# The last feed iteration in an order of its own, with own buffers for the last x1 and row, and the phase 2 rows split ahead of w2

**Profile.** How to read it: one execution, slowest core, us unless ns; L and a number is a source line. 1 busy time by engine, 2 the same in 40 slices (tenths; PEclk the granted TensorE clock), 3 DMA queues, 4 the chain that set the end, 5 groups by cost and what they waited for, 6 DMA issues and landing times. The chain is left out here.

```text
span 2875.2 us, 38758 instructions
## 1 busy us (share of the span) xinstructions
PE 2365.2 (82%) x10912; PEld 1560.2 (54%) x10912; DVE 2420.4 (84%) x3330; ACT 1525.9 (53%) x2780; POOL 1862.5 (65%) x1527
## 2 busy tenths in 40 slices
PE   5768897979797979797979797979796777699997
PEld 2445454545454545454545454545454544588886
DVE  2999989899999999999999999999999972466564
ACT  4556464646464656464646464656564522555453
POOL 1796778686868696869686868696969632123232
PEclk8969898989898989898989898989898888899998
DMA  7110101010101010101010111111101010323220
GB/s 239 40 52 30 44 23 66 23 68 23 67 23 68 23 66 24 60 31 59 31 58 33 52 38 42 49 39 51 52 31 52 23 52 15 105 76 106 75 76 30
DMA packets 84910, 152.12 MB, mean 53 GB/s; under 512 B 8876, under 2 KB 60402, under 8 KB 84672
## 3 DMA queue, kind: packets, MB, share of 16 engines
q1 hardware_dynamic: 78528, 132.83, 14.0%
q0 software_dynamic: 6144, 16.56, 1.6%
HBM read 115.38 MB, written 34.34 MB: 52 GB/s over the span
## 5 line engine op out<-in xcount | busy, mean ns | idle before, releaser
L357 POOL TENSOR_TENSOR ub<-u,b_all 128x512 f32<-128x512 f32 x1024 | 1278.8, 1278 | 238.7 <-DVE h L717 206.3
L717 DVE TENSOR_TENSOR_SCAN h<-dA,carry,ub 128x512 f32<-128x512 f32 x1024 | 1302.4, 1274 | 48.9 <-ACT dA L501 25.9
L501 ACT ACTIVATE dA<-dt,A 128x512 f32<-128x512 f32 x1024 | 693.7, 687 | 533.2 <-DVE h L717 514.2
L838 PE MATMUL hB<-cst,h 128*128 128x128 f32 x4096 | 693.7, 306 | 326.8 <-DVE h L717 222.4
L838 PEld LDWEIGHTS hB<-cst,h 128*128 128x128 f32 x4096 | 518.4, 155 | 675.3 <-issue 352.6
L694 DVE SCALAR_TENSOR_TENSOR acc<-hB,c_tok,acc 128x512 f32<-128x512 f32 x960 | 698.9, 728 | 68.3 <-PE hB L838 65.1
L844 PE MATMUL aB<-z,w_dt_s 128*128 128x512 f32 x480 | 230.3, 602 | 23.5 <-ACT u L575 14.6
L1269 POOL DMA_INDIRECT out<-y,rows x64 | 73.2, 1144 | 263.6 <-DVE y L1233 249.0
L844 PE MATMUL pB<-hnT,w_fg_s 128*128 128x512 f32 (+1 forms) x384 | 209.1, 672 | 27.3 <-DVE gu L758 26.6
L844 PE MATMUL pB<-w_fd_s,gu 128*128 128x256 f32 (+1 forms) x768 | 199.9, 391 | 0.1
L844 PE MATMUL pB<-hnT,w_fu_s 128*128 128x512 f32 (+1 forms) x384 | 191.5, 623 | 0.0
(11 more groups left out here) (183 smaller groups left out, 3485.9 us busy)
## 6 DMA issues: line engine op xcount, KB each, us to landing
b_all<-b_scratch SPq DMA_DIRECT2D x128, 512.0 KB, 3.8
b_all<-in_w SPq DMA_DIRECT2D x16, 1024.0 KB, 7.3
slots_dram<-row SPq DMA_DIRECT2D x16, 520.0 KB, 7.3
rows<-slots_dram SPq DMA_DIRECT2D x16, 520.0 KB, 3.7
xa<-in_x SPq DMA_DIRECT2D x16, 512.0 KB, 3.8
xp<-in_x SPq DMA_DIRECT2D x16, 512.0 KB, 6.8
out<-xlT SPq DMA_DIRECT2D x16, 512.0 KB, 3.2
w_dt_s<-in_w_dt SPq DMA_DIRECT2D x1, 1024.0 KB, 6.9
```

The source lines that it names most:

```text
L357: pool.tensor_tensor(ub[n % 2][:, d, :], u[par][:, d, :], b_all[:, n % 8, :], ALU.mult).then_inc(s["ub_ready"], 1)
L501: act.activation(dA[dA_bank(k)][:, :], dt[par][:, db, :], ACT.Exp, scale=A[:, db, n:n + 1]).then_inc(s["da_ready"], 1)
L717: dve.tensor_tensor_scan(h[n % 2][:, db, :], dA[dA_bank(k)][:, :], ub[n % 2][:, db, :], carry[:, k:k + 1], ALU.mult, ALU.add).then_inc(s[" ...
L838: last = pe.matmul(to[:, k * rows:(k + 1) * rows], tile, ident[0:rows, 0:rows], start=True, stop=True, is_transpose=True)
```

**Starting point.**

| what | value |
|---|---|
| time, median of 3 | 2882.66 us (2882.28 to 2890.74) |
| the profiled execution | 2877.0 us, span 2875.2 us |
| PE, DVE, ACT, POOL busy | 82%, 84%, 53%, 65% |
| mean granted TensorE clock | 0.902 |
| iteration 16, first down product of chunk 14 | 2361.64 us |
| last PE work of iteration 16 ends, down products of chunk 15 begin | 2416.93 us |
| row of chunk 14: last sum starts, its normalization on ScalarE starts | 2373.90, 2378.93 us (that takes 2.07 us) |
| first load of rows in phase 2 | 2459.10 us |

**Computes.**

```python
# block 1, x: [4, 2048, 256]
h = rmsnorm(x, norm1_w)
z = (h @ in_proj_w.T) * sigmoid(h @ gate_proj_w.T)          # 512 wide
dt = softplus(z @ dt_w.T + dt_b)
Bm, Cm = split(z @ x_proj_w.T)                              # 16 states each
h_state = scan(exp(dt * A), (dt * z) * Bm)                  # along the sequence
y = sum_n(h_state * Cm) + z * Dp
x1 = x + y @ out_proj_w.T
hn = rmsnorm(x1, ffn_norm_w)
ff = (silu(hn @ ffn_gate_w.T) * (hn @ ffn_up_w.T)) @ ffn_down_w.T   # 704 wide
x = layernorm(x + x1 + ff)
# block 2: top-1 of 8 experts, C = 1024 slots each, in token order
gates = softmax(x @ wg); e = argmax(gates)
disp[slot] = x
eo = relu(disp @ w1 + b1) @ w2 + b2                         # 256 -> 1024 -> 256
out = layernorm(x + eo[slot] * gate_val)
```

**Patch.** Iteration 16 takes its steps from LAST_STEPS: the out products stand at steps 4 to 7, the down products of chunk 14 at 8 to 11 and 16 to 19, the x1 transposes at 14 and 15, and the sum, normalization and routing of chunk 14 at later steps. The rings of that iteration follow. The x1 and row of chunk 15 lie in memory of ub, which is free after the last scan, so that iteration 17 waits for the older scatter only at the slots; two waits are added that the reuse needs. In phase 2 ScalarE splits the first rows between w1 and w2. Left out of the diff: the places where x1 and row are replaced by x1_of(c) and row_of(c), and the lines `at = steps(i)`.

```diff
@@ -34,6 +34,12 @@
     dve_gate_up=(39, 45, 48, 51, 54, 58), dve_row=(12, 19), dve_r_stats=20, dve_r_aggr=20, dve_logits=45,
     dve_choice=50, dve_slot=58, pool_lost=(39, 44), pool_sum=(51, 56), pool_dt=(56, 57), pool_u=(56, 63), pool_x1x=42, pool_scatter=63,
     pool_a_rsqrt=24, pool_p_rsqrt=28, pool_r_rsqrt=25, pool_b_rsqrt=50, act_first_fold=5, act_save=3,
+)
+
+LAST_STEPS = dict(
+    STEPS, pe_out=(4, 5, 6, 7), pe_down=(8, 9, 10, 11, 16, 17, 18, 19), pe_x1T=(14, 15), pe_xlT=(46, 50), pe_logits=53, pe_counts=59,
+    dve_x1=(5, 7), dve_row=(18, 20), dve_r_stats=21, dve_r_aggr=21, act_p_ss=8, act_x1n=10, act_hnT=(14, 15), act_row=39, act_xlT=(47, 51),
+    act_probs=55, act_base=57, pool_p_rsqrt=9, pool_r_rsqrt=26, dve_logits=54, dve_choice=56, dve_slot=60,
 )
 
 
@@ -140,13 +146,28 @@
             carry = sb("carry", [P, NS * DB])
             acc = sb("acc", [P, NT, DI])
             xp = sb("xp", [P, NT, D])
-            x1 = sb("x1", [P, NT, D])
+            x1_ring = sb("x1", [P, NT, D])
+            x1_last = ub[0][:, 0:2, :].rearrange("p a (b d) -> p (a b) d", d=D)
+
+            def x1_of(c):
+
+                return x1_last if first(c, NCH - 1) else x1_ring
+
             hnT = sb("hnT", [P, KD, T])
             gu = sb("gu", [P, FB, T])
             yT = work[:, :, :]
             x1n = work[:, 0:2, :].rearrange("p a (b d) -> p (a b) d", d=D)
-            row = sb("row", [P, NT, ROW])
-            row_index = row[:, :, :].bitcast(U32)
+            row_ring = sb("row", [P, NT, ROW])
+            row_last = ub[1][:, 0:3, :].rearrange("p a t -> p (a t)")[:, 0:NT * ROW].rearrange("p (t c) -> p t c", c=ROW)
+
+            def row_of(c):
+
+                return row_last if first(c, NCH - 1) else row_ring
+
+            def row_index(c):
+
+                return row_of(c).bitcast(U32) if first(c, NCH - 1) else row_ring[:, :, :].bitcast(U32)
+
             xlT = sb("xlT", [P, KD, T])
             base_out = xlT[:, :, :].rearrange("p a (b d) -> p (a b) d", d=D)
 
@@ -215,6 +236,10 @@
 
             at = STEPS
 
+            def steps(i):
+
+                return LAST_STEPS if first(i, NCH) else STEPS
+
 
 
             def in_order(*jobs):
@@ -226,16 +251,19 @@
                 (at["pe_bc"][0], "bc", "project"), *((at["pe_dt"][2 * d], f"dt{d}", "project") for d in range(DB)),
                 (at["pe_bcT"], "bcT", "project"), *((at["pe_xlT"][j], f"xlT{j}", "route") for j in range(2)),
                 (at["pe_logits"], "logits", "route"), (at["pe_counts"], "counts", "route"))
-            P_RING = [in_order((b, f"acc{b}", "feed"), (b + 2, f"acc{b + 2}", "feed"), (at["pe_down"][4 * b], f"down{b}", "route"),
+            def p_rings(at):
+                return [in_order((b, f"acc{b}", "feed"), (b + 2, f"acc{b + 2}", "feed"), (at["pe_down"][4 * b], f"down{b}", "route"),
                                (at["pe_out"][2 * b], f"out{b}", "feed"), (at["pe_x1T"][b], f"x1T{b}", "feed"),
                                *((at["pe_gate_up"][2 * f + b], f"{('gate', 'up')[b]}{f}", "feed") for f in range(FB))) for b in range(2)]
+
+            P_RING, LAST_P_RING = p_rings(STEPS), p_rings(LAST_STEPS)
 
             def before(ring, i, job=None):
 
                 if not isinstance(i, int):
                     return i * len(ring) + (before(ring, 2, job) - 2 * len(ring))
                 n = sum(on(stage, j) for j in range(-2, i) for _, stage in ring)
-                for name, stage in ring:
+                for name, stage in LAST_P_RING[P_RING.index(ring)] if first(i, NCH) and ring in P_RING else ring:
                     if name == job or job is None:
                         break
...
@@ -386,10 +414,13 @@
                     pool.wait_ge(s["b_vv"], 3 * c + 2)
                     pool.sem_inc(passed_pool, 1)
                     pool.tensor_scalar(vv["b"][:, :], vv["b"][:, :], 1.0, LN_EPS, ALU.mult, ALU.add).then_inc(s["b_vv"], 1)
+                    if first(c, NCH - 1):
+                        pool.wait_ge(s["base_ready"], NCH - 1)
                     pool.wait_ge(s["b_vv"], 3 * c + 3)
                     pool.tensor_tensor(rs["b"][:, :], vv["b"][:, :], inv_sqrt[:, :], ALU.pow).then_inc(s["b_rs"], 1)
 
                 def side(i, par, n):
+                    at = steps(i)
                     if on("norm", i) and n == at["pool_a_rsqrt"]:
                         rsqrt(ss["a"][:, :], 1.0 / D, RMS_EPS, "a", "a_ss", "a_vv", "a_rs", i + 2)
                         if first(i, -1):
@@ -424,21 +455,21 @@
                         if n == at["pool_x1x"]:
                             pool.wait_ge(s["xp_loaded"], 16 * (c + 1))
                             pool.wait_ge(s["x1n_ready"], c + 1)
-                            pool.tensor_tensor(x1[:, :, :], x1[:, :, :], xp[:, :, :], ALU.add).then_inc(s["x1x_ready"], 1)
+                            pool.tensor_tensor(x1_of(c)[:, :, :], x1_of(c)[:, :, :], xp[:, :, :], ALU.add).then_inc(s["x1x_ready"], 1)
                         if n == at["pool_p_rsqrt"]:
                             rsqrt(ss["p"][:, :], 1.0 / D, RMS_EPS, "p", "p_ss", "p_vv", "p_rs", c)
                     if on("route", i) and n == at["pool_scatter"]:
                         c = i - 2
                         pool.wait_ge(s["a_free"], a_count(i, "counts"))
                         pool.sem_inc(passed_pool, 1)
-                        pool.tensor_scalar(row_index[:, :, D + 1], token[:, :], 1.0, 0.0, ALU.mult, ALU.add).then_inc(s["token_moved"], 1)
+                        pool.tensor_scalar(row_index(c)[:, :, D + 1], token[:, :], 1.0, 0.0, ALU.mult, ALU.add).then_inc(s["token_moved"], 1)
                         pool.wait_ge(s["token_moved"], 2 * c + 1)
                         pool.sem_inc(passed_pool, 1)
                         pool.tensor_scalar(token[:, :], token[:, :], float(T), 1.0, ALU.add, ALU.mult).then_inc(s["token_moved"], 1)
                         pool.wait_ge(s["zeroed"], 16 * (S // T))
                         for t in range(NT):
                             pool.indirect_dma_start(out=slots_dram, out_offset=bass.IndirectOffsetOnAxis(slot_i[:, t:t + 1], 0),
-                                                    in_=row[:, t, :], in_offset=None, bounds_check=S - 1,
+                                                    in_=row_of(c)[:, t, :], in_offset=None, bounds_check=S - 1,
                                                     oob_is_err=False).then_inc(s["scattered"], 16)
 
...
@@ -600,17 +631,18 @@
                                        ACT.Copy).then_inc(s["a_free"], 1)
 
                 def feed(i, k):
+                    at = steps(i)
                     c = i - 1
                     if k == at["act_p_ss"]:
                         act.wait_ge(p_free[0], p_count(0, i, "out0"))
                         act.wait_ge(p_free[1], p_count(1, i, "out1"))
                         for t in range(NT):
-                            last = act.activation(x1n[:, t, :], x1[:, t, :], ACT.Square, accum_out=ss["p"][:, t:t + 1])
+                            last = act.activation(x1n[:, t, :], x1_of(c)[:, t, :], ACT.Square, accum_out=ss["p"][:, t:t + 1])
                         last.then_inc(s["p_ss"], 1)
                     if k == at["act_x1n"]:
                         act.wait_ge(s["p_rs"], c + 1)
                         for t in range(NT):
-                            last = act.activation(x1n[:, t, :], x1[:, t, :], ACT.Copy, scale=rs["p"][:, t:t + 1])
+                            last = act.activation(x1n[:, t, :], x1_of(c)[:, t, :], ACT.Copy, scale=rs["p"][:, t:t + 1])
                         last.then_inc(s["x1n_ready"], 1)
                     if k in at["act_hnT"]:
                         j = at["act_hnT"].index(k)
@@ -625,12 +657,13 @@
                         act.activation(gu[0:w, f, :], pB[0][0:w, :], ACT.Tanh, scale=0.5).then_inc(s["f_tanh"], 1)
 
                 def route(i, k):
+                    at = steps(i)
                     c = i - 2
                     if k == at["act_row"]:
                         act.wait_ge(s["r_rs"], c + 1)
                         act.wait_ge(s["r_shift"], 2 * c + 2)
                         for t in range(NT):
-                            last = act.activation(row[:, t, 0:D], row[:, t, 0:D], ACT.Identity, scale=rs["r"][:, t:t + 1], bias=shift["r"][:, t:t + 1])
+                            last = act.activation(row_of(c)[:, t, 0:D], row_of(c)[:, t, 0:D], ACT.Identity, scale=rs["r"][:, t:t + 1], bias=shift["r"][:, t:t + 1])
                         last.then_inc(s["row_ready"], 1)
                     if k in at["act_xlT"]:
...
@@ -765,24 +799,27 @@
                         dve.tensor_tensor(gu[0:w, f, :], pB[1][0:w, :], gu[0:w, f, :], ALU.mult).then_inc(p_free[1], 1)
 
                 def route(i, k):
+                    at = steps(i)
                     c = i - 2
                     if k in at["dve_row"]:
 
                         b = at["dve_row"].index(k)
                         if b == 0:
-                            if some(v := 64 * c):
```

(34 more changed lines are left out.)

**Forecast.** The prediction took TensorE's chain to set the time in phase 1's tail. First gate product 5.7 us earlier, then 25.2 us against 26.5, the rest unchanged: 7.0 us off 2882.66, giving 2875.7 us, range 2872.0 to 2880.0.

**Effect.** The kernel needs nearly the same time, 0.21% less.

Over 20 runs of each kernel, taken side by side, the changed kernel took 2877.02 us (median, 2866.68 to 2884.94) and the kernel before 2882.47 us (2877.79 to 2891.09). The ratio is 0.9979 with a 95% interval of 0.9970 to 0.9988, which is 6.1 us less (3.5 to 8.6). Single executions of one kernel lie up to 18 us apart, so the spans of two profiled executions can't be compared: that of the changed kernel happened to be a long one, 2882.4 us against 2875.2. What can be compared is the distance between two moments inside the stretch that changed.

A forecast was written before the change was run, and what follows sets the result against it.

The forecast's parts named there:

- TensorE bounds this stretch, and the reorder fills its wait: Tail of phase 1: TensorE's chain sets the time; down products laid over its 5.8 us wait; 7.0 us off 2882.66.
- The first gate product 5.7 us sooner: Last feed iteration: from acc's last eviction at about 2362.3, summed terms put the first gate product at about 2384.7, not 2390.4.
- The clock stays high through the short new waits: TensorE, gate and up products to logits and counts: the 25.2 us forecast assumes the clock stays high.
- The gate and up products take 25.2 us instead of 26.5: First gate product to last down products: six pairs 20.6, transposes 1.1, logits 1.9, counts 0.4, one stall about 1.3 us.
- The own buffers give nothing: End of phase 1: the last down products end the chain, not the old scatter, so own buffers give nothing.
- Splitting the rows ahead of w2 gives nothing: Start of phase 2: transposes, not the w2 split, already released the second row split; moving it gives about nothing.
- The way to slower: Clock drops in new waits, late row normalization holds several gate products; last down products past 2417, kernel 2886; slower 0.05.

**Why the prediction was right in time and effect, and wrong in one term.**

The main cause of the measured 6.1 us is that TensorE, which sets the pace of the last feed iteration, no longer stands still for 5.8 us in its middle. Counted from the first transpose of acc, its last down products began at 53.3 us instead of 59.3, and the rest of phase 1 kept its length (42.13 against 42.17 us). The runs split these 6.0 us:

| kernel | last down products begin |
|---|---|
| before | 59.3 us |
| before, idle wait filled with products of no use | 55.3 us |
| changed | 53.3 us |
| changed, the 0.84 us ahead of the out products filled too | 51.7 us |

The first step, 4.0 us, is the clock alone: nothing was reordered, TensorE only kept busy. The new order itself is worth 55.3 - 51.7 = 3.6 us, both at full clock. That is a net figure: laying down products over the norm of x1 brings the first gate product 5.1 us forward (26.6 us instead of 31.7), and the gate and up products behind it take 1.5 us longer (25.1 us instead of 23.6), because one more group of transposes of the older row stands among them and the late normalization of that row holds one of them up. The changed kernel gives 1.6 us back, because its out products begin at the low clock.

- **TensorE bounds this stretch, and the reorder fills its wait.** Right. The forecast was 7.0 us off 2882.66, to 2875.7 us; the traces show 6.0 us less, the timing 6.1 (3.5 to 8.6), and the median was 2877.02 us. The order alone, with the row buffer and the new split order of phase 2 taken out, put the last down products at 53.3 us as well; its time, 0.9987 of before (0.9974 to 1.0001), does not show the gain by itself.
- **The first gate product 5.7 us sooner.** This is the term that was mis-sized: it came 28.2 us behind the first transpose of acc instead of 32.8, so 4.6 us. The forecast took the 7.2 us that the out products had needed, at full clock, behind 12.2 us of down products. In their new place they follow the transposes of acc, which run at half clock (0.50), and they took 8.6 us at a mean of 0.82. With one idle product in the wait of 0.84 us ahead of them the clock was up from their first product, and they took 7.2 us again. The other terms of that sum held (down products 5.93 and 5.96 us for 6.1 each, row sum 0.97 for 0.9, x1 transposes 1.07 for 1.1, eviction 0.92 for 0.9).
- **The clock stays high through the short new waits.** Right: 1.00 in every stretch from the first down products to the last ones, over waits of 0.97 and 0.92 us. In the kernel before, 5.8 us without a product were followed by transposes at a clock of 0.50. The Trainium skill, "TensorE: Matmul & The Clock Gate", section "HAM oscillation — how this bites in real kernels", says that waits between bursts of products can throttle the array so that the next burst starts at half rate; this trace agrees. The forecast counted the clock in its durations without saying how much of the gain it was; with the wait filled and nothing reordered it was 4.0 of the 6.0 us.
- **The gate and up products take 25.2 us instead of 26.5.** Right: 8.43 + 16.66 = 25.1 us (the forecast's terms add to 25.3). The late normalization of row held up one gate product and no more: from the second gate product's start to the third's it took 4.9 us, where 3.43 was the pace; 0.4 of the difference is a group of transposes that stands there now, and about 1.0 us is the stall, forecast at 1.3. The saving of 1.4 us is a sum of two that the forecast did not set apart: 2.9 us won by the clock, 1.5 us lost by the new order.
- **The own buffers give nothing.** Right. With row back in the old buffer the first row sum came 3.4 us later and the second at the same distance, 12.0 us behind the down products' start; with the buffers alone the last down products began at 59.3 us. The own x1 is needed all the same: the new order writes x1 of the last chunk before row of the one before has been summed from the old one.
- **Splitting the rows ahead of w2 gives nothing.** Right. Alone it made 1.0001 of the time (0.9985 to 1.0017), and the first h product came 3.5 us behind the first row transpose with or without it. An effect of a few microseconds further on in phase 2 is not shut out by that interval; the change as a whole leaves little room for one, since the timing's 6.1 us (3.5 to 8.6) are already met by the 6.0 us of the last feed iteration.
- **The way to slower** (the clock falls in the new waits and several gate products are held up) did not happen in any trace of the new order.

**What to carry to other kernels.**

In a tail where one engine alone sets the pace, look for independent work to lay over its longest wait, and charge that wait twice: its length, and the products behind it that run at the low clock (here 4.0 us of clock, and 3.6 us of overlap after what the new order costs elsewhere). A wait that can't be filled with useful work can be filled with products of no use, if they are cut to its length: 13 of them gained 4.0 us here, 24 gained nothing. When a job moves, its duration moves with the clock of its new place: take it from a row at the clock that its new neighbour runs at, not from its old row. Before giving a buffer of its own to whatever waits, check whether a later member of the same chain is bound by something else; here the buffer took 3.4 us off a wait, and nothing came sooner for it.

**What the runs showed of the hardware.**

- A wait of 0.84 us put off the rise of the clock by 3 us and more. In all five traces of the old order the clock rose about 4.5 us behind the first transpose of acc, with down products following the transposes without a break. The kernel before, 4.0 to 4.8 and 4.8 to 6.3 us behind that transpose (the granted clock is the third number from the end):

```profile
2361.64:2362.40 0.76, 0.76 (x2) 0.66 (x3) 0.70 (x1) 0.00 (x0) 0.00 (x0) 0.66 0.00 0
2362.40:2363.90 1.50, 1.50 (x8) 1.33 (x7) 0.00 (x0) 0.00 (x0) 0.00 (x0) 1.00 0.00 0
```

  In both traces of the new order with 0.84 us of idle between the last transpose and the out products it was 0.50 up to 7.8 us and then rose. Windows of the changed kernel with the old row buffer, 6.3 to 7.8, 7.8 to 9.3 and 9.3 to 13.0 us behind its first transpose:

```profile
2358.08:2359.58 1.50, 1.50 (x5) 1.23 (x4) 0.00 (x0) 0.00 (x0) 0.00 (x0) 0.50 0.00 0
2359.58:2361.08 1.50, 1.50 (x8) 1.25 (x8) 0.00 (x0) 0.00 (x0) 0.00 (x0) 0.96 0.00 0
2361.08:2364.78 3.70, 3.70 (x19) 3.26 (x18) 0.69 (x1) 0.00 (x0) 0.00 (x0) 1.00 0.00 0
```

  One idle product in that wait removed the delay, in the one trace taken of it: full clock at the first out product. At full clock, waits of 0.97 and 0.92 us did not lower it. The Trainium skill, "TensorE: Matmul & The Clock Gate", section "What's actually happening", puts it so: "the default state is throttled, and activity releases the throttle". The traces agree, and show beside it that while the clock is still low a wait can cost more than its length: this one of 0.84 us cost 1.55 us on top.
- The iteration repeats itself closely: in four traces of the old order up to its x1 transposes the distances agree within 0.02 us, and in the two of the new order the last down products begin at 53.27 us both times. Phase 2 does not: from the first h product to the end of the span it took 408.9 us in the kernel before, 417.8 in the changed kernel, 409.0 in the changed kernel without the row buffer and the new split order, 415.1 with the own buffers alone, 408.2 in the changed kernel with the idle product, and 412.5, 407.1 and 408.4 in the kernel before with the new split order of phase 2, with 24 and with 13 idle products. Long and short ones are found with either order, so this spread, larger than the effect under study, isn't put down to the change. It goes with the clock: of the 20 executions of the changed kernel the longest (2884.94 us) had a mean granted clock of 0.901 and the shortest (2866.68 us) one of 0.908. Which of the two causes the other is open.
